# A GRU, attention, RK4 and fp8 FFN layer on one core: bias loads, input transposes and the gate product's two scales

**Profile.** The page is one execution under the profiler, slowest core; times in us unless marked ns, Lnnn a source line. Parts: engine busy times, 40 slices in busy tenths (PEclk is TensorE's granted clock), DMA queues, the critical chain, the costliest instruction groups (busy, mean ns, idle before and its releaser), DMA issues.

```text
span 1654.7 us, 46345 instructions
## 1 busy us (share of the span) xinstructions
PE 1491.5 (90%) x16582; PEld 930.7 (56%) x16623; DVE 1122.2 (68%) x3561; ACT 587.3 (35%) x1902; POOL 400.2 (24%) x554
## 2 busy tenths in 40 slices
PE   5999999997699999999999996788888888888884
PEld 2333333336576766757576744566666666666652
DVE  2676777766674756556474714578888888888885
ACT  2444444541202021110202012445555555555552
POOL 0222211210000000000000001245555555555554
PEclk9999999998899999999999998999999999999997
DMA  7111112116000000000000032001111111111111
GB/s 293 47 51 46 44 49 73 57 26 175 1 1 26 0 25 2 24 6 19 25 0 25 0 127 102 24 27 36 36 37 33 33 32 35 32 37 42 35 34 33
DMA packets 90692, 72.44 MB, mean 44 GB/s; under 512 B 32472, under 2 KB 82824, under 8 KB 89608
## 3 DMA queue, kind: packets, MB, share of 16 engines
q1 hardware_dynamic: 71128, 59.38, 12.0%
q10 hardware_dynamic: 17744, 6.49, 1.6%
q0 software_dynamic: 1760, 5.77, 1.2%
HBM read 54.66 MB, written 16.94 MB: 43 GB/s over the span
## 4 chain that ended last, share of the span: by engine, by line
PE 74%; DVE 11%; issue 6%; ACT 5%; DMA 2%; POOL 2%; SPq 1%; DVEq 0%; POOLq 0%; ACTq 0%
PE ps L659 13%; PE ps L649 13%; PE ps L754 12%; PE ps L587 10%; PE ps L597 10%; PE ps L693 3%; PE ps L744 3%; PE ps L717 3%; ACT mem L962 2%; DVE mem L1283 2%; DVE mem L1325 2%; ACT ps L954 2%; PE ps L768 1%; PE ps L670 1%; DVE ps L1293 1%
## 5 line engine op out<-in xcount | busy, mean ns | idle before, releaser
L754 PE MATMUL ps<-mem 128*32 128x128 f32 x8192 | 282.1, 279 | 81.4 <-ACT mem L962 78.4
L754 PEld LDWEIGHTS ps<-mem 128*32 128x32 f32 x8192 | 214.3, 111 | 156.6 <-ACT mem L962 109.1
L649 PE MATMUL ps<-mem 128*128 128x512 f32 x512 | 224.6, 592 | 0.0
L659 PE MATMUL ps<-mem 128*128 128x256 f32 x1024 | 222.3, 379 | 0.0
L659 PEld LDWEIGHTS ps<-mem 128*128 128x128 f32 x1024 | 193.9, 190 | 26.0
L512 POOL TENSOR_TENSOR mem<-mem 128x128 f32<-128x128 f32 x64 | 30.9, 483 | 731.2 <-ACT mem L957 731.2
L587 PE MATMUL ps<-mem 128*32 128x384 f32 x2048 | 179.7, 492 | 0.7 <-DMA mem<-in_xT 0.7
L597 PE MATMUL ps<-mem 128*32 128x384 f32 x2048 | 177.6, 487 | 2.4 <-DVE mem L1110 2.4
L929 ACT ACTIVATE mem<-mem 128x512 f32<-128x512 f32 x32 | 19.7, 630 | 390.9 <-DVE mem L1223 390.9
L649 PEld LDWEIGHTS ps<-mem 128*128 128x128 f32 x512 | 95.6, 190 | 109.7 <-issue 109.3
L962 ACT ACTIVATE mem<-mem 128x64 f32<-128x64 f32 x512 | 102.7, 248 | 116.4 <-DVE mem L1283 116.3
(11 more groups left out here) (141 smaller groups left out, 2110.8 us busy)
## 6 DMA issues: line engine op xcount, KB each, us to landing
mem<-x_scr SPq DMA_DIRECT2D x128, 64.0 KB, 1.8
mem<-in_xT SPq DMA_DIRECT2D x64, 64.0 KB, 2.0
mem<-in_Wq SPq DMA_DIRECT2D x1, 4096.0 KB
mem<-in_Wo SPq DMA_DIRECT2D x1, 4096.0 KB, 20.8
mem<-in_x SPq DMA_DIRECT2D x16, 256.0 KB, 2.7
x_scr<-mem SPq DMA_DIRECT2D x32, 128.0 KB, 2.3
q_scr<-mem SPq DMA_DIRECT2D x64, 64.0 KB, 1.6
mem<-q_scr SPq DMA_DIRECT2D x64, 64.0 KB, 1.9
```

The lines of the kernel that those rows point to most:

```text
L649: mm = pe.matmul(ps[:, 6 + pr, :], aoT[:, h, pr * P:pr * P + P], wo[:, h, :], start=(h == 0), stop=(h == HEADS - 1))
L659: mm = pe.matmul(ps[:, h % Q_BANKS, 0:BLK], wq[:, c, h * DH:(h + 1) * DH], xnb[:, c, :], start=(c == 0), stop=(c == NC - 1))
L754: mm = pe.matmul(ps[32 * j:32 * j + 32, st % 2, 0:P], thT[:, c, :], ct[:, c, j * P:(j + 1) * P], start=False, stop=(c == NC - 1), skip_gro ...
```

**Old kernel.**

- median of 3 runs: 1656.17 us (1653.96 to 1657.05)
- the profiled execution's own time: 1656.58 us
- its span: 1654.7 us, 46345 instructions
- PE (TensorE) busy: 1491.5 us (90%)
- PEld (weight loads): 930.7 us (56%)
- DVE (VectorE): 1122.2 us (68%)
- ACT (ScalarE): 587.3 us (35%)
- POOL (GpSimd): 400.2 us (24%)
- mean granted TensorE clock: 0.978

**Task.**

```python
# 1: GRU over time, state starts at cond_2048 (one step per token)
gi = x_t @ W_ih + b_ih; gh = h @ W_hh + b_hh
r = sigmoid(i_r + h_r); z = sigmoid(i_z + h_z); n = tanh(i_n + r * h_n)
h = (1 - z) * n + z * h
# 2: layer norm of the states, causal attention (one K/V head), Wo
x = x + attention(hs, gamma, Wq, Wkv, Wo)
# 3: RK4 over time, state (q, p) starts at cond_2048, four stages a token, drive = x_t
dq = q - q**3 / 3 - p + drive + tanh(q) @ coupling.T + bias
dp = EPSILON * (q + ALPHA - BETA * p)          # then clip to +-20
# 4: FFN of the RK4 states q; every row and every weight row scaled to fp8 (e4m3)
qx = fp8(q[:, idx] / scale_x)                   # scale_x: one per token
g = qlinear(qx, w_gate); u = qlinear(qx, w_up)  # times scale_x and a scale per weight row
t = silu(g) * u
x = x + qlinear(fp8(t / scale_t), w_down)
```

**Patch.** Four things are changed. (a) The start: the biases come as full rows built on the host, in two loads issued by ScalarE, one addition on VectorE joins them, and ScalarE's copy seeds the first two banks too; `W_hh` is loaded in two halves and the input tokens are loaded ahead of both weights. The three-part bf16 split of the bias and its four matmuls are gone. (b) TensorE turns the FFN's input rows (`qx8`) in slot 9, where it was slot 10; ScalarE's copy of them out of PSUM stays in slot 10. (c) The gate product's scaling was one VectorE instruction (L1423: PSUM times the token's scale times the weight rows' scale). Now ScalarE copies PSUM with the token's scale and GpSimd multiplies by the rows' scale in place; Silu and the steps behind it move to other slots. (d) VectorE forms the next token's drive in stage 3, where it was stage 0.

```diff
@@ GpSimd
+            def gate_rescaled(i, m):
+                pool.wait_ge(f_gsc, GU_T * i + m + 1)
+                pool.tensor_tensor(gsc[m % 2], gsc[m % 2], gs_row[:, m * GU_N:(m + 1) * GU_N], ALU.mult).then_inc(f_gs, 1)
             def slot(k, tile):
-                    if k in (13, 14):                  # tile(0)
-                        gate_scaled(i, k - 13)
+                i = tile(2)
+                if i is not None and k == 10:          # was k == 11
...
+                    pool.tensor_tensor(yout, ysc, x1t, ALU.add).then_inc(f_out, 1)
                 i = tile(1)
-                    if k in (12, 15):
-                        t_rounded(i, k // 15)
+                    if k in (12, 14):
+                        t_rounded(i, k // 14)
+                    if k in (0, 2):
+                        gate_rescaled(i, 2 + k // 2)
                     if k in (1, 3):
                         gate_scaled(i, 2 + k // 2)
+                i = tile(0)
+                    if k in (12, 13):
+                        gate_rescaled(i, k - 12)
+                    if k in (14, 15):
+                        gate_scaled(i, k - 14)
@@ TensorE
-                    if k == 10:
+                    if k == 9:
                         pe.wait_ge(f_q8, i + 1)
                         for c in range(NC):
                             mm = pe.transpose(ps[:, 6, 0:2 * P]..., qx8[:, c * P:(c + 1) * P], id_b)
@@ ScalarE
+            def gate_out(i, m):
+                act.wait_ge(f_g, GU_T * i + m + 1)
+                if m == 0:
+                    act.wait_ge(f_xsx, i + 1)
+                wait_if(act, f_sig, GU_T * i + m - 1)
+                bank = 2 + GU_ORDER.index(("g", m)) % 2
+                act.activation(gsc[m % 2], ps[:, bank, 0:GU_N], ACT.Copy, scale=xsx).then_inc(f_gsc, 1)
             def slot(k, tile):
-                    if k in (13, 14):                  # tile(0)
-                        silu_part(i, k - 13)
+                    if k in (12, 13):
+                        gate_out(i, k - 12)
+                    if k in (14, 15):
+                        silu_part(i, k - 14)
+                    if k in (0, 2):                    # tile(1)
+                        gate_out(i, 2 + k // 2)
                     if k in (1, 3):
                         silu_part(i, 2 + k // 2)
@@ VectorE
-                if st == 0 and not (last and s == 3):
+                if st == 3 and not end:
                     drive_sum(t + 1, (s + 1) % 4, g + 1 + (s == 3))
-                    if k in (12, 13):                  # tile(0)
-                        gate_part(i, k - 12)
-                    if k == 14:
-                        gated_part(i, 0)
+                    if k == 15:
+                        gated_part(i, 0)
-                    if k in (0, 2):                    # tile(1)
-                        gate_part(i, 2 + k // 2)
-                    if k in (1, 2, 5, 6):              # largest value of a part of t
+                    if k in (0, 2, 5, 6):
-                    if k == 15:
+                    if k == 13:
                         t_added(v, 1)
@@ start
-            act.wait_ge(bias_mm, 1)
-            act.activation(bias_bc, ps[:, 4, :], ACT.Copy).then_inc(bias_kept, 1)
+            rows_of_bias = ((bias_bc, gate_bias), (bias_hn, state_bias))
+            for dst, src in rows_of_bias:
+                act.dma_start(dst, src).then_inc(b_ld, 16)
+            for bank in range(2):
+                act.wait_ge(gate_bits, bank + 1)
+                act.activation(ps[:, bank, :], bias_bc, ACT.Copy).then_inc(gate_seed, 1)
```

More of the change, by code:

```diff
@@ L84 @@
 T_PARTS = ((0, 6 * P), (6 * P, INNER))
-GROUP_STEPS = 15
+GROUP_STEPS = 14
 def wait_if(eng, sem, value):
@@ L134, in take, with gru_attn_rk4_ffn @@
         return a
-def gru_attn_rk4_ffn(nc, xT, x, cond_quad, cond_T, W_ih, W_hh, bias_ih, bias_hh, sel, gamma, Wq, Wkv, Wo,
+def gru_attn_rk4_ffn(nc, xT, x, cond_quad, cond_T, W_ih, W_hh, gate_bias, state_bias, gamma, Wq, Wkv, Wo,
                      couplingT, bias_quad, w_gate, w_up, w_down, down_idx, ident, mean_of, trig, mask,
@@ L206, in gru_attn_rk4_ffn @@
         rh, npre, nval, zh, omz, nz = (f32(g.take(P), P) for _ in range(6))
[L207 to L214, removed]
+        bias_hn = f32(g.take(2 * P), 2 * P)
+        id_b1 = bf16(g.take(P // 2), P)
         part_mean, part_sq = f32(g.take(T), T), f32(g.take(T), T)
@@ L266, in gru_attn_rk4_ffn @@
         tam, tsx, tsy, trs, xam, xnew, xsx, xrs = (f32(w.take(1), 1) for _ in range(8))
-        (wih_ld, whh_ld, w_att, b_ld, c_ld, xt_ld0, xt_ld1, h0_ld, st_ld, wraw_ld, idx_ld, wd_ld, x_ld, x1_wr, q_ld, x1_ld,
+        (wih_ld, whh_ld0, whh_ld1, w_att, b_ld, c_ld, xt_ld0, xt_ld1, h0_ld, st_ld, wraw_ld, idx_ld, wd_ld, x_ld, x1_wr, q_ld, x1_ld,
          o_wr, ct_ld) = (sem(n) for n in (
-             "wih_ld", "whh_ld", "w_att", "b_ld", "c_ld", "xt_ld0", "xt_ld1", "h0_ld", "st_ld", "wraw_ld", "idx_ld", "wd_ld", "x_ld",
+             "wih_ld", "whh_ld0", "whh_ld1", "w_att", "b_ld", "c_ld", "xt_ld0", "xt_ld1", "h0_ld", "st_ld", "wraw_ld", "idx_ld", "wd_ld", "x_ld",
              "x1_wr", "q_ld", "x1_ld", "o_wr", "ct_ld"))
-        xt_ld = [xt_ld0, xt_ld1]
+        xt_ld, whh_ld = [xt_ld0, xt_ld1], [whh_ld0, whh_ld1]
         q_wr = [sem(f"q_wr{i}") for i in range(4)]
         drive_ld = [sem(f"drive_ld{i}") for i in range(4)]
-        bias_split, gx_mm, gates_mm, rz_done, rh_done, npre_done, n_done, zh_done, omz_done, nz_done, h_done, hT_done, hs_cp = (
-            sem(n) for n in ("bias_split", "gx_mm", "gates_mm", "rz_done", "rh_done", "npre_done", "n_done",
+        gx_mm, gates_mm, rz_done, rh_done, npre_done, n_done, zh_done, omz_done, nz_done, h_done, hT_done, hs_cp = (
+            sem(n) for n in ("gx_mm", "gates_mm", "rz_done", "rh_done", "npre_done", "n_done",
                              "zh_done", "omz_done", "nz_done", "h_done", "hT_done", "hs_cp"))
-        bias_mm, bias_kept, gate_seed = sem("bias_mm"), sem("bias_kept"), sem("gate_seed")
+        gate_bits, bias_kept, gate_seed = sem("gate_bits"), sem("bias_kept"), sem("gate_seed")
         (part_done, tok_mean_mm, tok_var_mm, tok_mean_done, dev_done, tok_rstd_done, tok_v, mean_wr, rstd_wr, mean_ld, rstd_ld, xc_done) = (
@@ L288, in gru_attn_rk4_ffn @@
              "p_done", "pT_mm", "pT_cp", "pv_mm", "ao_cp", "wo_mm", "x1_done"))
-        w_v, w_rs, w_scaled, w_q8, w_tr, w_cp, wgu_wr, wd_wr, w_kept, idb_done, gather_go, stack_ld, ws_wr, ffn_ld = (
+        w_v, w_rs, w_scaled, w_q8, w_tr, w_cp, wgu_wr, wd_wr, w_kept, idb_done, gather_go, ws_wr, ffn_ld = (
             sem(n) for n in ("w_v", "w_rs", "w_scaled", "w_q8", "w_tr", "w_cp", "wgu_wr", "wd_wr", "w_kept", "idb_done",
-                             "gather_go", "stack_ld", "ws_wr", "ffn_ld"))
+                             "gather_go", "ws_wr", "ffn_ld"))
         rk_start, rk_bits, rk_clip_go = sem("rk_start"), sem("rk_bits"), sem("rk_clip_go")
@@ L299, in gru_attn_rk4_ffn @@
              "f_vt", "f_t8", "f_tT", "f_tTcp", "f_y", "f_out", "f_xe", "f_xa", "f_ta", "f_ysc"))
+        f_gs, f_xsx = sem("f_gs"), sem("f_xsx")
         PRIMED = 1
         block = ctx.enter_context(nc.Block())
-        N_BIAS, N_CONST = 5, 4
+        N_CONST = 4
         @block.sync
         def _(sp):
[L310 to L315, removed]
             sp.dma_start(xt[0], xT[0].rearrange("p (c b) -> p c b", c=NC)).then_inc(xt_ld[0], 16)
@@ L319, in _ @@
             sp.dma_start(h_q[1], cond_quad).then_inc(h0_ld, 16)
+            sp.wait_ge(b_ld, 32)
             sp.dma_start(wih, W_ih.rearrange("p (c n) -> p c n", c=NC)).then_inc(wih_ld, 16)
[L322 to L325, removed]
+            for half, ld in enumerate(whh_ld):
+                rows = slice(2 * half, 2 * half + 2)
+                sp.dma_start(whh[:, rows, :], W_hh.rearrange("p (c n) -> p c n", c=NC)[:, rows, :]).then_inc(ld, 16)
             sp.dma_start(idx.bitcast(I32), down_idx[0:P, :]).then_inc(idx_ld, 16)
@@ L546, in slot @@
                         pool.tensor_tensor(qx8, vq, eq, ALU.subtract).then_inc(f_q8, 1)
-                    if k in (13, 14):
-                        gate_scaled(i, k - 13)
[L549 to L552, removed]
-                    if k in (12, 15):
-                        t_rounded(i, k // 15)
                 i = tile(2)
-                if i is not None and k == 11:
+                if i is not None and k == 10:
                     pool.wait_ge(f_ysc, i + 1)
@@ L561, in slot @@
                     pool.tensor_tensor(yout, ysc, x1t, ALU.add).then_inc(f_out, 1)
+                i = tile(1)
+                if i is not None:
+                    if k in (12, 14):
+                        t_rounded(i, k // 14)
+                    if k in (0, 2):
+                        gate_rescaled(i, 2 + k // 2)
+                    if k in (1, 3):
+                        gate_scaled(i, 2 + k // 2)
+                i = tile(0)
+                if i is not None:
+                    if k in (12, 13):
```

(71 more changed lines are left out.)

**Outcome.** About level: a run takes 0.22% less time than it did.

| | before | whole change |
|---|---|---|
| median, 20 runs each | 1655.95 us (1653.56 to 1658.18) | 1652.44 us (1650.68 to 1654.43) |
| span of the profiled execution | 1654.7 us | 1650.6 us |
| VectorE, ScalarE, GpSimd busy | 1122.2, 587.3, 400.2 us | 1094.7, 616.7, 464.3 us |

The ratio is 0.9978 (95% interval 0.9972 to 0.9985): 3.5 us faster, where 19 us were forecast.

What follows compares the result with a forecast made beforehand. The prediction took the RK4 scan's chain of waits from TensorE to VectorE, ScalarE and back as the bound. Its terms summed as 1656 - 33 + 15 = 1638 us; it predicted 1637 us, range 1620 to 1653 us.

Steps and rivals of the forecast that it cites:

- The drive sum holds the result back by 0.20 us in stage 0, and nearly fits in stage 3: RK4 scan: VectorE comes last in stage 0; in stage 3 it still waits 0.25 us for TensorE in slot 11.
- With slot 12's gate product gone, these slots give 1.1 us a group, 18 us: RK4 scan: moved drive sum plus removed gate product (0.49 us to the next start), until TensorE limits; 18 us in 16 groups.
- Turning the input rows a slot earlier gives 0.85 us a group, 13 us: Slot 10: ScalarE's copy waits 1.91 us for transposes and VectorE idles 1.00 us; done in time, this saves 13 us.
- The output sum leaves for slot 10, which pays part: GpSimd, slots 12 to 15: moving this sum away partly offsets two added 0.93 us products and the earlier second rounding.
- VectorE waits for GpSimd in slot 15, 0.6 us a group, 10 us: Stage 3: GpSimd, about full in slots 12 to 15, scales `sig` late; a loss of 10 us.
- The rival by which GpSimd's backlog delays the seed in each group by over 2.5 us: Slots 12 to 15: late clipped p delays the next token's seed; about 1665 us; slower by over 0.2% had chance 0.08.
- The start gives 2 us: Start of the kernel, without the bias split: about 2 us saved, given as an estimate.
- The last tile's longer way through GpSimd costs 3 us: The last tile: its longer way through GpSimd was put down as a loss of 3 us.
- ScalarE's copy in slot 0 costs 2 us: Slot 0: ScalarE's copy stands beside its other copy there, a loss of 2 us.

**Why the prediction was right in direction and wrong in size.**

The main cause of the small outcome is what changed on GpSimd when the gate product's scaling was split over ScalarE and GpSimd: two instructions in other slots, and a longer chain behind the scan. The same change without the split took 1633.9 us, with it 1652.4 us. These 18.5 us eat most of what the drive sum and the earlier transposes earn: alone, against a kernel before at 1656.0 us, they took 1643.7 and 1638.4 us.

In the steady groups of the scan the added products themselves cost nothing. What costs is:

- the output sum in slot 10, where it was slot 11: in the change without the split this move alone took the kernel from 1633.9 to 1641.8 us, 7.9 us;
- the second rounding ahead of the last p step, where it was behind it: put back in the whole change, it gave 1644.6 us, 7.8 us less;
- the three groups behind the scan, 52.7 us with the split and 47.8 us without, 4.9 us.

With the output sum in slot 10 and the rounding behind the p step in both, a steady group takes 36.1 us without the split and 36.0 us with it and its smaller moves on the other engines. (The three amounts add up to more than 18.5 us, as each was measured beside other neighbours.) The split with both instructions in their old slots was not run. Apart from the split, the misplaced copy at the start adds 3.6 us.

Point by point, as the prediction put it:

- *The drive sum holds the result back by 0.20 us in stage 0, and nearly fits in stage 3.* Right when it is moved alone: it gave 0.20 us in each of the four slots 0, 4, 8 and 12, 12.4 us in all, and slots 11 and 15 did not grow. In the whole change VectorE comes last in both of these slots, and the sum lies in front of the result for 0.20 us of each.
- *With slot 12's gate product gone, these slots give 1.1 us a group, 18 us.* Too much: they gave 0.81 us (0.27, 0.20, 0.20 and 0.15) in a steady group and 11.7 us over the scan, as the slots of the first groups hold little FFN work and give less. Slot 12 was to give about 0.5 us (1.1 less 0.20 for each of the others) and gave 0.15, although its gate product was gone from VectorE; without the split, with the product still there, it gave 0.28. In the whole change TensorE waited 1.10 us for the next token's seed, and the seed started behind GpSimd's clipped p, which was late.
- *Turning the input rows a slot earlier gives 0.85 us a group, 13 us.* The mechanism is right and was even undersized alone: 0.97 us a group. In the whole change it gave 0.55 us; the other 0.42 us belong to the next point.
- *The output sum leaves for slot 10, which pays part.* This is the step that failed, and the largest miss. In slot 10 GpSimd's 1.28 us sum runs into VectorE's t addition of slot 11, which takes 1.58 us where it took 0.95, and now sets the end of that slot; the p step behind it takes 1.17 us, and the seed of slot 12 comes late. With nothing but this sum moved from slot 11 to 10, in the change without the split, slots 11 and 12 rose by 0.42 and 0.21 us and the kernel went from 1633.9 to 1641.8 us. The prediction put this move down as relief for GpSimd and did not ask what VectorE runs at that time.
- *VectorE waits for GpSimd in slot 15, 0.6 us a group, 10 us.* Right: slot 15 lost 0.71 us a group, 10.0 us over the scan, with a wait of 1.22 us for the scaled `sig`. With the second rounding (1.54 us) alone put back behind the p step the slot was at 2.13 us again, and the kernel at 1644.6 us. The rival by which GpSimd's backlog delays the seed in each group by over 2.5 us did not come true; the wait for `sig` came first, and the late seed cost 0.13 us in slot 12 (2.46 us against 2.33 without the split).
- *The start gives 2 us.* Wrong in sign; this estimate was made from the removed bias split alone. The first two GRU steps' matmuls did start 0.83 us earlier, but the copy of the bf16 identity had also moved, behind the first pair of GRU steps, and TensorE waits for it before its third step: 3.87 us, and then 32 matmuls in 4.25 us where they took 2.76, at a mean granted clock of 0.64. The last step's matmuls began 3.7 us later. With the copy alone put back the kernel took 1648.8 us, 3.6 us less.
- *The last tile's longer way through GpSimd costs 3 us.* It cost 5.3 us; this term was mis-sized. Behind the scan nothing hides GpSimd's two added products of 0.93 us ahead of part 0's: VectorE's wait for GpSimd went from 2.50 to 5.94 us at one place. The rounding, also ahead of it there, is not the cause, as these groups took 52.7 us with it put back too.
- *ScalarE's copy in slot 0 costs 2 us.* No loss was found: slot 0 fell by 0.27 us, to 2.26 us, and without the split it stood higher, at 2.35 us.

Put together from the profiles, over all sixteen groups: slots 0, 4, 8 and 12 give 11.7 us, slot 11 gives 9.9 us and the slots not named 1.5 us; slot 15 takes 10.0 us, the start 3.65 us and the end 5.3 us. That leaves the 4.1 us by which the spans differ. Some of the gain is in the first groups and was not in the prediction's sum: the third one took 40.6 us before and 37.2 after, where a steady group fell by only 0.6 us, with a mean granted clock of 0.66 between 1100 and 1110 us before and 1.00 after. Why the clock fell in one kernel there and not in the other wasn't tried.

**What to carry to other kernels.**

An engine with idle time in the totals (GpSimd was busy 24% of the span) can be full in the very slots where work is added; count its work between two deadlines, in program order, and then look at what the other engines run beside it. When work is moved to GpSimd, or moved there in time, check which VectorE instruction with both inputs in SBUF it will meet, for the one that starts second gets longer. Try each move of an instruction to another slot by itself: here two such moves cost 7.9 and 7.8 us, while the products they were made for cost nothing in the steady groups. And read every line of a diff that changes its place in an engine's program, for a copy of 0.29 us that someone else waits for cost more than the whole bias preparation saved.

**What the runs showed of the hardware.**

GpSimd and VectorE slow each other when both read two SBUF tensors, and it is the second to start that gets longer. In each of the twelve steady groups VectorE's 128x768 addition took 1.57 to 1.60 us beside GpSimd's 128x512 sum begun 0.50 us ahead of it, and 0.95 us in slot 11 of the kernels that have the sum in another slot. In the group shown, the sum began first, at 1365.20, and kept its 1.28 us; the addition, begun at 1365.70, lasted 0.63 us longer than alone; and the p step begun at 1366.43, inside it, took 1.17 us instead of 0.47. The same pair in the other order stands in the groups without RK4, here in the kernel before:

```profile
1621.12 0.95 DVE L1416 TENSOR_TENSOR mem<-mem 128x768 f32<-128x768 f32 x1
```

```profile
1621.29 1.91 POOL L561 TENSOR_TENSOR mem<-mem 128x512 f32<-128x512 f32 x1 [2.33 <-DVE mem L1398]
```

Now the addition begins first and keeps its 0.95 us, and the sum takes 1.91 us instead of 1.28. These durations fit an order in which the one that starts first is served and the other waits. The Trainium skill, "SBUF — State Buffer", section "Who interferes with whom", says that a VectorE instruction with two SBUF inputs contends with a GpSimd instruction that reads SBUF; the runs agree. It also puts issue order above the shape of an instruction in deciding who is blocked, and the two orders fit that.

One VectorE instruction of 0.58 us became 0.54 us on ScalarE and 0.94 us on GpSimd, with a second handover between engines. In the steady groups of the scan this cost nothing by itself (36.0 us a group against 36.1, with the other instructions in the same slots of GpSimd); behind the scan, where the chain that ends last runs through GpSimd, the three groups took 52.7 us against 47.8.
